# A selective scan whose B-weighted input is formed on TensorE from diagonal matrices laid out by DMA

**Profiler page.** The page is one execution under the profiler, slowest core; times in us unless marked ns, Lnnn a source line. Parts: engine busy times, 40 slices in busy tenths (PEclk is TensorE's granted clock), DMA queues, the critical chain, the costliest instruction groups (busy, mean ns, idle before and its releaser), DMA issues. The chain is left out here.

```text
span 26328.3 us, 441002 instructions
## 1 busy us (share of the span) xinstructions
PE 24250.9 (92%) x150944; PEld 17914.1 (68%) x150944; DVE 22430.6 (85%) x22384; ACT 21136.1 (80%) x41992; POOL 20375.4 (77%) x13385
## 2 busy tenths in 40 slices
PE   8999989998899988999889998899988999889998
PEld 4688646886468864688646886468864688646886
DVE  6799867998679986799867998679986799867998
ACT  5799757997579975799757997579975799757997
POOL 3699846998369984699836998369983699836998
PEclk9999999999999999999999999999999999999999
DMA  0111101111011110111101111011110111101111
GB/s 9 35 51 50 44 6 36 51 51 44 6 36 51 51 44 6 36 51 51 44 6 36 50 51 44 5 36 51 51 44 5 36 51 51 44 5 36 51 51 44
DMA packets 650166, 986.83 MB, mean 37 GB/s; under 512 B 204448, under 2 KB 221728, under 8 KB 644640
## 3 DMA queue, kind: packets, MB, share of 16 engines
q1 hardware_dynamic: 647904, 957.96, 12.7%
HBM read 890.60 MB, written 67.11 MB: 36 GB/s over the span
## 5 line engine op out<-in xcount | busy, mean ns | idle before, releaser
L1453 DVE TENSOR_TENSOR_SCAN arena<-arena,ps 128x512 f32<-128x512 f32 x12288 | 14606.2, 1258 | 161.7 <-PE ps L1616 123.8
L1853 ACT ACTIVATE arena<-arena 128x512 f32<-128x512 f32 x12288 | 8415.9, 720 | 80.7 <-PE ps L1655 80.5
L2070 POOL TENSOR_TENSOR arena<-arena 128x1536 f32<-128x1536 f32 x2304 | 7985.0, 3478 | 9.0 <-ACT arena L1885 8.6
L1655 PE MATMUL ps<-ident,arena 128*128 128x128 f32 x49152 | 6598.3, 274 | 24.5 <-POOL arena L2070 10.1
L1655 PEld LDWEIGHTS ps<-ident,arena 128*128 128x128 f32 x49152 | 5589.1, 141 | 556.9 <-issue 447.7
L1608 PE MATMUL ps<-arena 128*128 128x128 f32 x24576 | 3187.2, 279 | 362.4 <-DVE arena L1453 362.0
L1608 PEld LDWEIGHTS ps<-arena 128*128 128x128 f32 x24576 | 2926.8, 192 | 668.2 <-DVE arena L1453 470.3
L1616 PE MATMUL ps<-ident,arena 128*128 128x128 f32 x18432 | 2657.8, 275 | 161.4 <-DVE arena L1453 156.1
L1616 PE MATMUL ps<-ident,scaled 128*128 128x128 f32 x18432 | 2620.3, 274 | 78.8 <-DVE arena L1453 77.5
L2070 POOL TENSOR_TENSOR arena<-arena,spare 128x1536 f32<-128x1536 f32 x768 | 2666.0, 3471 | 27.1 <-ACT arena L1885 11.0
L1616 PEld LDWEIGHTS ps<-ident,arena 128*128 128x128 f32 x18432 | 2093.6, 141 | 595.0 <-DVE arena L1453 405.9
(11 more groups left out here) (203 smaller groups left out, 37364.6 us busy)
## 6 DMA issues: line engine op xcount, KB each, us to landing
arena<-rows SPq DMA_DIRECT2D x2304, 256.0 KB, 3.1
spare<-rows SPq DMA_DIRECT2D x768, 256.0 KB, 3.1
arena<-x SPq DMA_DIRECT2D x18, 1536.0 KB, 13.0
x<-arena SPq DMA_DIRECT2D x16, 1536.0 KB, 10.7
arena<-x SPq DMA_DIRECT2D x64, 384.0 KB, 8.4
out<-arena SPq DMA_DIRECT2D x64, 384.0 KB, 3.0
rows<-xd SPq DMA_DIRECT2D x256, 64.0 KB, 1.6
arena<-L_conv_fc_w SPq DMA_DIRECT2D x16, 576.0 KB, 5.3
```

Source lines behind the costliest of these rows:

```text
L1453: nc.vector.tensor_tensor_scan(flip(states(b, n, t)), flip(states(b, n, t)), flip(bank(b, n, t)), carry[:, k, N2 * n + t:N2 * n + t + 1], ...
L1655: ins = nc.tensor.matmul(m.ps[:, t, j * 128:(j + 1) * 128], states(b, n, t)[:, j * 128:(j + 1) * 128], m.ident[:, :], start=(n == SUMS[t][ ...
L1853: nc.scalar.activation(states(b, n, t), delta[:, b % 2, t, :], ACT.Exp, scale=aneg[:, b // NT, t, n:n + 1]).then_inc(at["da_ready"], 1)
L2070: nc.gpsimd.tensor_tensor(out, out, each, ALU.mult).then_inc(at["hp_ready"], 1)
```

**Starting point.**

| | before |
|---|---|
| time, median of 3 (lowest to highest) | 26323.75 us (26310.17 to 26324.59) |
| span of the profiled execution | 26328.3 us |
| TensorE matmul busy | 24250.9 us, 92% |
| VectorE busy | 22430.6 us, 85% |
| ScalarE busy | 21136.1 us, 80% |
| GpSimd busy | 20375.4 us, 77% |
| in 1600 to 2000 us, inside a scan: TensorE, VectorE, ScalarE, GpSimd busy | 386.37, 399.39, 396.88, 399.42 of 400 us |
| mean of `decay`; `scale`; `diagonal`, each one on ScalarE | 720; 611; 397 ns |
| mean of `times_c` on GpSimd; on VectorE | 3478; 1733 ns |
| DMA in 1600 to 2000 us | 52 GB/s, 0.18 of the DMA engines' time |

**Reference program.**

```python
x_dbl = jnp.einsum('bkdl,kcd->bkcl', xs, x_proj_weight)
dts, Bs, Cs = jnp.split(x_dbl, [R, R + N], axis=2)        # R = 12, N = 16
dts = jnp.einsum('bkrl,kdr->bkdl', dts, dt_projs_weight)
delta = jax.nn.softplus(dts + dt_projs_bias[None, :, :, None])
def step(h, inp):
    u_l, d_l, B_l, C_l = inp
    dA = jnp.exp(d_l[..., None] * A)
    dBu = d_l[..., None] * B_l[:, :, None, :] * u_l[..., None]
    h = dA * h + dBu
    y = jnp.sum(h * C_l[:, :, None, :], axis=-1)
    return (h, y)
```

**Modification.** All 16 states take their input from a diagonal matrix of B, and ScalarE no longer makes it. The columns of B are written by DMA, in pairs of 8 bytes, onto the diagonals of a zeroed DRAM tensor, and 4 states' matrices (2 pairs of states, interleaved) are loaded by one DMA of 1 MB. `scale`, `diagonal`, `middle`, `subtract`, `spread_c` and the bf16 parts are gone. VectorE multiplies nothing by C any more. For states 4, 7, 11 and 14 TensorE transposes the states into one of two side banks of PSUM (`lay_aside`), ScalarE scales them by a column of C on the way to SBUF (`weigh`), and TensorE adds them to the sum by a matmul with the identity (`add_weighed`). GpSimd keeps 12 states. The softplus chain, the projections and the turning of delta times u share the two side banks, and every engine's list has a new order. The table set of exp and ln is asked for once at the start of the scan, as before.

```diff
-POOL_C = (0, 1, 2, 4, 5, 6, 8, 9, 10, 12, 13, 14)
-DVE_C = tuple(n for n in range(NS) if n not in POOL_C)
-DIAGONAL = (2, 6, 10, 14)
...
+ACT_C = (4, 7, 11, 14)
+POOL_C = tuple(n for n in range(NS) if n not in ACT_C)
+HR = 4
+PARTS4 = 4
+GROUPS = NS // PARTS4
...
+    weighed = m.scaled
+    diagonals = [m.take(PARTS4 // 2 * N4, 256).rearrange("p (q j) (c n) -> p q j c n", j=N4, n=2) for _ in range(2)]
...
+    def diagonal_rows(b, g):
+        return bass.AP(spread.tensor, spread[b % 2, g, 0, 0:1].offset,
+                       [[N4 * 128 * PARTS4 + 2, 128], [256, PARTS4 // 2 * N4], [1, 2]])
...
         @block.vector
-            def times_c(b, n):
...
-                nc.vector.tensor_tensor(out, out, each, ALU.mult).then_inc(at["hc_ready"], 1)
...
         @block.tensor
             def turn_back(b, n, t):
...
-                if n in DIAGONAL:
...
-                    for j in range(N4):
-                        ins = nc.tensor.matmul(bank(b, n, t)[:, j * 128:(j + 1) * 128], turned[b % 2][:, j, t * 128:(t + 1) * 128],
-                                               diagonals[no % 2][:, j, :], start=True, stop=True)
...
                 for j in range(N4):
-                    ins = nc.tensor.transpose(bank(b, n, t)[:, j * 128:(j + 1) * 128],
-                                              scaled[nth(b, n, SCALED) % 2][:, j, t * 128:(t + 1) * 128], m.ident[:, :])
+                    ins = nc.tensor.matmul(bank(t)[:, j * 128:(j + 1) * 128], turned[b % 2][:, j, t * 128:(t + 1) * 128],
+                                           diagonals[group % 2][:, n % PARTS4 // 2, j, :, n % 2], start=True, stop=True)
                 ins.then_inc(at["back_mm"], 1)
...
+            def lay_aside(b, n, j):
...
+                for t in range(N2):
+                    ins = nc.tensor.transpose(aside(b, f"states{n}.{j}")[:, t * 128:(t + 1) * 128],
+                                              states(b, n, t)[:, j * 128:(j + 1) * 128], m.ident[:, :])
+                ins.then_inc(at["aside_mm"], 1)
+
+            def add_weighed(b, n, j):
...
+                for t in range(N2):
+                    ins = nc.tensor.matmul(m.ps[:, t, j * 128:(j + 1) * 128], m.ident[:, :], weighed[:, h % HR, t * 128:(t + 1) * 128],
+                                           start=False, stop=(last_in_bank(n, t) and j == N4 - 1))
+                ins.then_inc(at["weighed_mm"], 1)
...
         @block.scalar
-            def scale(b, n, j):
...
-            def diagonal(b, n, j):
...
+            def weigh(b, n, j):
...
+                nc.scalar.activation(weighed[:, h % HR, :], aside(b, f"states{n}.{j}")[:, 0:D2], ACT.Copy,
+                                     scale=rows_cols[:, b % 2, (NS + n) // 2, j, n % 2:n % 2 + 1]).then_inc(at["aside_out"], 1)
...
         @block.gpsimd
-            def scale(b, n, j):
...
-            def middle(b):
...
         @block.sync
+            def keep_diagonal(b, g):
...
+                sp.dma_start(diagonal_rows(b, g), rows_cols[:, b % 2, PARTS4 // 2 * g:PARTS4 // 2 * (g + 1), :, :].rearrange("p q j n -> p (q j) n")).then_inc(at[D_KEPT[g]], 16)
+
+            def load_diagonal(b, g):
...
+                group = GROUPS * b + g
+                sp.wait_ge(at[D_KEPT[g]], 16 * (b + 1))
+                if group >= 2:
+                    sp.wait_ge(at["back_mm"], N2 * PARTS4 * (group - 1))
+                sp.dma_start(diagonals[group % 2], spread[b % 2, g].rearrange("p (q j c n) -> p q j c n", q=PARTS4 // 2, j=N4, n=2)
+                             ).then_inc(at[D_IN[group % 2]], 16)
...
+    spread = nc.dram_tensor("spread", (2, NS // 4, 128, 4 * T), F32, kind="Internal").ap()
```

More of the change, by code:

```diff
@@ L125, in take, with constants, _ @@
         return a
-def constants(m):
+def constants(m, spread):
     nc = m.nc
-    with Stage(nc, "filled", "cut", "grouped") as (filled, cut, grouped), nc.Block() as block:
+    m.start(0)
+    zeros = m.take(spread.shape[3])
+    with Stage(nc, "filled", "cleared", "grouped") as (filled, cleared, grouped), nc.Block() as block:
+        @block.sync
+        def _(sp):
+            sp.wait_ge(filled, 2)
+            for i in range(2):
+                for g in range(spread.shape[1]):
+                    sp.dma_start(spread[i, g], zeros).then_inc(cleared, 16)
+            sp.wait_ge(cleared, 32 * spread.shape[1])
         @block.gpsimd
@@ L1347, in scan_weights, with numbers, selective_scan @@
     return (xpw, dtw, aneg, dtb, dsk), loads
-def selective_scan(m, xc, y, weights, rows, a):
+def numbers(order, per_block):
+    no, count = {}, 0
+    for b in range(-2, BLOCKS + 3):
+        for what, ahead in order:
+            if 0 <= b + ahead < BLOCKS:
+                no[b + ahead, what] = count
+                count += 1
+    assert count == per_block * BLOCKS
+    return no
+def selective_scan(m, xc, y, weights, rows, spread, a):
     nc = m.nc
@@ L1357, in selective_scan @@
     m.start(0)
-    m.take(2 * N2, P + DTR)
+    m.take(2 * N2, ROWS44)
     cbc = [m.take(T) for _ in range(RC - 1)] + [m.spare]
+    y_turned = [m.take(T) for _ in range(2)]
     delta = m.take(2, N2, T)
-    du = m.take(2, N2, T)
+    du = m.take(N2, T)
     hs = m.take(HS, N2 * T)
     turned = [m.take(N4, D2) for _ in range(2)]
-    scaled = (m.scaled, m.take(N4, D2))
-    y_turned = m.take(T)
-    diagonals = [m.take(N4, 128) for _ in range(2)]
+    diagonals = [m.take(PARTS4 // 2 * N4, 256).rearrange("p (q j) (c n) -> p q j c n", j=N4, n=2) for _ in range(2)]
     assert m.top <= 6 * SLOT, m.top
+    weighed = m.scaled
     xd, sp_e = m.xd, m.sp_e
[L1369 to L1373, removed]
+    rows_cols = m.cols
     skip = y[:, :, L - 128:]
-    IN, CB, AH = 3, 6, 7
+    IN, ASIDE = 3, 6
     def block_of(b, v, t):
@@ L1408, in nth, with last_in_bank @@
         return len(which) * b + which.index(n)
[L1410 to L1420, removed]
     def summed(b, n, t):
-        return NS * b + SUMS[t].index(n) + 1
+        return len(POOL_C) * b + SUMS[t].index(n) + 1
+    def last_in_bank(n, t):
+        return BANK_ENDS[t] == n
     def exists(b):
@@ L1482, in _ @@
                 past, ahead = b - 1, b + 1
-                times_c(past, 15)
+                scan(past, 14, 0)
+                scan(past, 14, 1)
+                scan(past, 14, 2)
+                scan(past, 15, 0)
+                scan(past, 15, 1)
+                scan(past, 15, 2)
+                scan(b, 0, 0)
+                scan(b, 0, 1)
+                scan(b, 0, 2)
                 scan(b, 1, 0)
@@ L1505, in _ @@
                 scan(b, 7, 1)
+                scan(b, 7, 2)
                 correct(ahead, 1)
-                scan(b, 7, 2)
                 scan(b, 8, 0)
@@ L1527, in _, with free_aside, rows_of, turn_rows @@
                 scan(b, 13, 2)
[L1528 to L1537, removed]
         @block.tensor
         def _(pe):
-            def rows_of(b, t):
+            def free_aside(b, what):
+                no = aside_no[b, what]
+                if no >= 2:
+                    pe.wait_ge(at["aside_out"], no - 1)
+            def rows_of(b):
                 if not exists(b):
                     return
[L1544 to L1553, removed]
+                free_aside(b, "rows")
+                if b >= 2 * NT:
+                    pe.wait_ge(at["xpw_in"], 32 * (b // NT - 1))
+                for t in range(N2):
+                    ins = nc.tensor.matmul(shaped(b, aside(b, "rows")[0:ROWS44, :]), xpw[:, b // NT % 2, t, :], block_of(b, xc, t),
+                                           start=(t == 0), stop=(t == N2 - 1))
+                ins.then_inc(at["aside_mm"], 1)
+            def turn_rows(b):
+                if not exists(b):
+                    return
+                free_aside(b, "cols")
+                pe.wait_ge(at["aside_out"], taken(b, "rows"))
+                for c in range(N4):
+                    ins = nc.tensor.transpose(aside(b, "cols")[:, c * 2 * NS:(c + 1) * 2 * NS], xd[0:2 * NS, c * 128:(c + 1) * 128],
+                                              m.ident[0:2 * NS, 0:2 * NS])
+                ins.then_inc(at["aside_mm"], 1)
+            def delta_of(b, t):
                 if not exists(b):
@@ L1618, in turn_back @@
                 ins.then_inc(at["back_mm"], 1)
[L1620 removed]
+            def lay_aside(b, n, j):
                 if not exists(b):
                     return
[L1623 to L1627 removed]
+                free_aside(b, f"states{n}.{j}")
+                pe.wait_ge(at["scanned"], N2 * (NS * b + n + 1))
+                for t in range(N2):
+                    ins = nc.tensor.transpose(aside(b, f"states{n}.{j}")[:, t * 128:(t + 1) * 128],
+                                              states(b, n, t)[:, j * 128:(j + 1) * 128], m.ident[:, :])
+                ins.then_inc(at["aside_mm"], 1)
@@ new lines, in add_weighed @@
+            def add_weighed(b, n, j):
+                if not exists(b):
+                    return
+                h = N4 * nth(b, n, ACT_C) + j
```

(223 more changed lines are left out.)

602 lines of the change are left out of this document (194 added, 408 removed), and 4 rows, old and new, of the table ASIDE_USES.

**Outcome.** The edit cost 21.4% of the run time.

The changed kernel takes 31964.21 us (median of four runs, 31953.74 to 31972.81) against 26324.17 us (26310.17 to 26326.45) for the kernel before. The ratio is 1.2143, 95% interval 1.2126 to 1.216. The difference is 5640 us, or over the 256 blocks 22.0 us a block: 64.8 us has become 86.8.

A forecast was written before the change was run, and what follows sets the result against it. TensorE alone was to set the block: 43.0, 34.0 and 7.7 us make 85, with waiting 86 against 64.8, +5400 us over 256 blocks. Forecast 31700 us, 8 times in 10 between 31000 and 32900.

The forecast's parts named there:

- Which engine: Inside a scan, all four engines nearly full at 64.8 us a block; work taken off VectorE and GpSimd goes to TensorE.
- A real matmul counts as two records, a transpose as one: On TensorE, a transpose of 128 columns is one record, a real fp32 matmul of the same size two.
- The sum: TensorE's block after: 43.0 us way back, 34.0 us for 312 other records, 7.7 us long ones: 85 us; 86 with waiting.
- DMA as a possible brake: 7 MB a block instead of 3 and 4096 8-byte writes might hold up loads, growing the block to 90 us.
- The side engines: After the change, a block's work is about 59 us on VectorE, about 61 on ScalarE and about 54 on GpSimd.
- The step on ScalarE: ScalarE trades scales and diagonals for 16 weighings, which makes about 61 us a block.
- The other side: TensorE takes two-word-step matmuls much faster; ScalarE sets a 61 us block, kernel about 25350 us; faster by over 0.2%: 0.04.

**Why the prediction was right.**

**The main cause.** The change moved the multiplication by B, and by C for four states, onto TensorE as real fp32 matmuls, and TensorE, which had about 5 us of slack (worked out from the distances of its starts) in a block of 64.8 us, became the only engine that sets the time: a block grew from 64.8 to 86.8 us, and the kernel from 26324 to 31964. Its 128-column records in a block went from 456 to 696, and all its records from 484 (6146 in 822 us, 12.69 blocks) to 717 (6724 in 9.38 blocks). Their starts lie 0.109 to 0.114 us apart. TensorE was busy 822.00 of 822 us while VectorE had 590.34. With the diagonal matmuls written as transposes, and every wait and DMA kept, the kernel fell from 31964 to 26214 us. With 144 transposes a block of the kernel before written as real matmuls, and nothing else changed, that one rose from 26321 to 29690 us.

**Which engine.** The prediction said that all four engines were nearly full and that the work taken from VectorE and GpSimd goes to TensorE. Shown: in 400 us of a scan the busy time went from 386, 399, 397 and 399 us (TensorE, VectorE, ScalarE, GpSimd) to 400, 288, 249 and 246.

**A real matmul counts as two records, a transpose as one.** The prediction counted so, and both kernels show it: 48 and 192 diagonal matmuls a block made 96 and 384 records, 144 sums by transpose made 144. Writing the 48 matmuls that add the weighed states as transposes halved their records and took 5.5 us off the block, where 48 x 0.112 and a little make 5.6. The Trainium skill, FP8 and Floating Point Precision, TensorE Precision Notes, says that a true FP32 matmul makes four passes through the array. The trace fits this if each of the two records holds two of them, which no run here shows by itself: two records of 512 columns took 0.85 us at granted clock 1.00, the level of 2.4 GHz, and four times 512 columns, taken at one a cycle, are 0.85 us by this estimate.

**The sum.** Forecast was 85 us of TensorE's work (84.7 before rounding) and 1 us of waiting, 31700 us for the kernel. Measured was 86.8 us, and 31964. TensorE's matmuls had no idle time in the trace; of its weight loads ten waited for GpSimd in 822 us, 7.6 us in all, so waiting was at most 0.8 us a block. What was missing was work. The diagonal records took 0.114 us each, not 0.112, which is 43.9 us for 384 instead of 43.0. The two long records of a delta projection took 1.06 us, not 0.86, 0.6 us more for three projections; a group of the same shape stood in the trace before, where its next start also came 1.05 us later, and was not read. The 96 records that add the weighed states took 0.112 us, not 0.109, 0.3 us more, and the four short records that turn the rows of B and C, 0.36 us a block, stood in no term. Together these make 86.9 us. That the forecast came within 0.8% is in part luck: its 1 us for waiting, which no row gave, stood in for half of the work that it lacked.

**DMA as a possible brake.** The prediction allowed up to 90 us a block if 7 MB and 4096 small writes a block held up the loads. That brake was not there: with an eighth of the diagonals' loads and of nearly all their stores the kernel took 31967.82 us against 31964.21. And at blocks of 61 us the full DMA still kept up, at 121 GB/s.

**The side engines.** VectorE was forecast at about 59 us, ScalarE at about 61, GpSimd at about 54. With TensorE relieved of both kinds of real matmuls a block took 61.1 us, and in its trace (644 scans, 13.42 blocks in 822 us) VectorE was busy 60.4 us a block, ScalarE 53.0 and GpSimd 52.9. The step on ScalarE missed by 8 us. Its 61 us come out if the durations of single instructions are added, and these overlap their neighbours: in this trace, too, ScalarE's durations add up to 840 us, and it was busy for 711.78. This did not touch the result, since ScalarE was far from the bound either way, but it named the wrong engine for the other outcome that the prediction gave, a block of 61 us set by ScalarE and 25350 us. That the kernel with both kinds as transposes took 25360 us is luck: VectorE set that block. VectorE's 60.4 us are 1.4 more than forecast because its corrections in the softplus took 56.5 us of the 822, 4.2 us a block, where three at the 0.66 us of the kernel before make 2; the last section shows what held them.

**The other side.** That TensorE might take an operand in steps of two words much faster than the spacing seen did not happen: it takes it slightly slower, 31964 us against 31759 with neighbouring words.

**What to carry to other kernels.**

Before work is moved to TensorE because its matmuls "have room", count its records a block and price them by the distance of their starts, not by their lengths (276 ns here, of which 0.11 us counts) and not by its busy share: before the change TensorE was busy 97% of a scan and had 5 us of 64.8 to spare, and with both kinds of matmul as transposes it was busy 98% (807.51 of 822 us) while VectorE set the block. A transpose of an fp32 tile and a real fp32 matmul of the same tile differ by a factor of two; folding a scaling into a transpose by way of a diagonal matrix therefore costs a record, here 0.11 us for each 128 x 128 tile, and pays only where TensorE has that time free. When four engines are balanced, relief of two is worth nothing if it is paid by a third: here 960 us could be won and 6600 were spent.

**What the runs showed of the hardware that was not expected.**

- A moving fp32 operand in steps of two words costs 2.1 ns more for a record of 128 columns than one of neighbouring words (205 us over 384 records x 256 blocks). The Trainium skill, SBUF — State Buffer, in the note on "cachelines" under Door 1, says that SBUF has lines of 16 bytes and that two accesses to a line are enough for full bandwidth, which a step of two words gives; the measurement is close to that but not equal, 0.6% of the kernel's time.
- VectorE's correction in the softplus (128x512, three a block) waited inside its own duration for GpSimd. In the kernel before it reads one tile from PSUM; there all 38 in 822 us took 653 to 671 ns, though GpSimd was at work on each start. In the changed kernel it reads both tiles from SBUF. Its mean of 983 ns mixes two kinds: 19 that started while GpSimd was idle took 0.67 us, and 10 that started during a multiply of GpSimd took 1.58 to 1.61 and ended 0.54 to 0.55 us after that multiply had ended. The rows show the kernel before, then the changed one with one correction of each kind:

```profile
2014.93 3.46 POOL L2070 TENSOR_TENSOR arena<-arena,spare 128x1536 f32<-128x1536 f32 x1
2016.71 0.67 DVE L1474 SCALAR_TENSOR_TENSOR sp_e<-arena,ps 128x512 f32<-128x512 f32 x1
```

```profile
1616.50 3.49 POOL L2031 TENSOR_TENSOR arena<-arena,spare 128x1536 f32<-128x1536 f32 x1 [2.11 <-ACT arena L1887]
1618.92 1.61 DVE L1473 SCALAR_TENSOR_TENSOR sp_e<-arena,sp_e 128x512 f32<-128x512 f32 x1
...
1637.71 1.54 POOL L2055 TENSOR_TENSOR arena<-arena 128x512 f32<-128x512 f32 x1
1641.98 0.67 DVE L1473 SCALAR_TENSOR_TENSOR sp_e<-arena,sp_e 128x512 f32<-128x512 f32 x1
```

It is hidden in the changed kernel, where VectorE has time. With both kinds of real matmuls as transposes 26 of the 40 corrections started during GpSimd's work and took up to 2.08 us, and there VectorE sets the block:

```profile
L1473 DVE SCALAR_TENSOR_TENSOR sp_e<-arena,sp_e 128x512 f32<-128x512 f32 x40 | 56.5, 1412 | 0.0
```

No run put one operand back into PSUM and left the rest as it was, so that the place of the operand makes the difference is read from traces and not shown by an edit.
- TensorE's granted clock stayed at 1.00 in the scan even where nearly all its records were transposes: with both kinds of real matmuls written so it was 1.00 from 1500 to 2322 us, with 6160 of 6396 records transposes and 236 records of 512 columns real matmuls.
